# First graph layer placed inside the bodies of the attention and gated pipeline, its rows turned by DMA

## The chip, the cores and the metric

The kernel runs on one core of one Trainium2 chip. The metric is device microseconds for one execution: 1496.31 us before the change, the median of three runs (1495.99 to 1500.7). All times below are in microseconds (us) unless marked ns.

## The reference

`x` is 64 graphs x 128 nodes x 256 features; four layers each add to it. Every layer starts from `h = relu(layernorm(x))`.

```python
h = relu(layernorm(x)); x = x + gat(h)      # first layer
h = relu(layernorm(x)); x = x + attention(h)  # 8 heads, masked by adj
h = relu(layernorm(x)); x = x + gated(h)    # 3 GRU-like steps over adj
h = relu(layernorm(x)); x = x + (adj @ h) @ W3 + b3

def gat(h):
    wh = h @ W
    e = leaky_relu(wh @ a1 [:, None] + wh @ a2 [None, :], 0.2) * adj
    return elu(softmax(e) @ wh + beta * wh)
```

## The kernel before, in words

`x` stays in SBUF as `x_res`, nodes on the 128 partitions. The 64 graphs are worked on in 16 groups of 4. Each float32 operand of a product is split in two float16 parts (HI, LO), and a product is three passes (`product`, line 61): ScalarE copies or casts the HI part, VectorE or GpSimd subtracts it for the LO part. So most results take the path TensorE, ScalarE, VectorE or GpSimd, TensorE.

There are four blocks, one after another, with a barrier of all engines between two: `load_constants` (weights, split), `gat_layer` (first layer), `attention_and_gates` (second and third), `conv_layer` (fourth). Each engine has its own instruction list, in the order written by hand; semaphores tie the lists together, and an instruction that waits holds back all behind it on its engine.

`gat_layer` is a pipeline of five stages; group i is loaded and normed while group i-4 is finished. Its rows are turned by TensorE: 4 transposes of the probabilities and 8 of the normed rows for each group (lines 516 and 523), with the results in five PSUM tensors of its own.

`attention_and_gates` runs bodies. Body d works on group d's gated steps, on the attention of group d+2 (four graphs, one after another), on the projections q, k, v of group d+3 (`front`) and on the norm of group d+4 (`norm`). A body has three slots, each with one gated step and, beside it, the "side" pieces 0 to 8: even ones score a graph, odd ones mix the graph before and project (`score_graph`, `others`). Bodies -4 to -1 come ahead of the first gated step: body -4 norms group 0, body -3 projects it, bodies -2 and -1 do the attention of groups 0 and 1. There the PSUM banks `a_ps` and `gate_ps` and the buffers of the gated steps stand unused. Here rows are turned by DMA (`dma_start_transpose`) that SyncE issues, one after another, in its own written order.

The lines that the profile's rows name: 421 subtracts the row maximum (GpSimd), 480 is the first layer's exponential, 448 and 450 take its product `wh` out of PSUM (ScalarE), 486 and 492 are its ELU's two passes on ScalarE, 434 and 416 its two additions to `x_res` (GpSimd), 366 its mask product (VectorE); 1194 and 1203 are the attention's exponential and cast, 1074 its LO part on GpSimd, 865 the norm's scaling on VectorE, 1381 the scoring of a graph.

## Time and profile before

| | |
|---|---|
| median of three runs | 1496.31 us |
| the profiled execution | 1495.08 us |
| its span, first to last instruction | 1493.2 us |
| mean granted TensorE clock | 0.948 of full speed |
| TensorE busy | 80% of the span |
| VectorE busy | 69% |
| ScalarE busy | 58% |
| GpSimd busy | 56% |

The time is the execution's; the span is what the trace covers, 1.9 us less in the profiled execution. Stages differ: the busy share over the whole span says little about one of them. A window row gives the busy time of each engine in a stretch. A row of the timeline gives the start, the duration (of a merged run: from the first start to the last end) and, in brackets, how long the engine had been idle before and what ended that.

### The profile page before, as it was taken

The numbers are of one execution on the slowest core, as the hardware profiler recorded it, in microseconds if no ns is written. First come the engines' busy times: TensorE is split into PE (matmuls) and PEld (weight loads), VectorE is DVE, ScalarE is ACT, GpSimd is POOL, SyncE is SP. The second block draws the span as 40 slices with busy tenths as digits, with TensorE's granted clock in tenths as the row PEclk, the third lists the DMA queues.
The fourth block names the chain that finished last, engine by engine and source line by source line (L and its number), as shares of the span: only waits on it lengthen the run. The fifth ranks groups of instructions, "written<-read, shape, count | busy, mean of one in ns | idle before, by whom it ended". The sixth has DMA issues, their size and how long they took to land. (4 is left out here: it accounts for less than half of the span.)

```text
span 1493.2 us, 30740 instructions
## 1 busy us (share of the span) xinstructions
PE 1196.5 (80%) x10406; PEld 707.0 (47%) x10406; DVE 1031.8 (69%) x2806; ACT 872.3 (58%) x1771; POOL 838.6 (56%) x779
## 2 busy tenths in 40 slices
PE   0777772555798989999898999989898999995476
PEld 0555551233454555455455545545554554542465
DVE  6788984456658686685768668576776655542897
ACT  1676772444575666657566665757566574442574
POOL 3365663144555666555566655566665566442585
PEclk9998996766999999999999999999999999998799
DMA  4420000244364434534433453443345443110022
GB/s 141 133 71 0 0 1 15 46 75 83 57 100 75 68 65 79 83 65 82 79 65 64 80 82 65 82 79 65 64 79 92 69 68 68 29 29 15 29 97 101
DMA packets 322419, 98.44 MB, mean 66 GB/s; under 512 B 301936, under 2 KB 322160, under 8 KB 322288
## 3 DMA queue, kind: packets, MB, share of 16 engines
q1 hardware_dynamic: 322288, 96.70, 34.1%
q8 instruction: 81, 1.33, 0.4%
q14 instruction: 50, 0.41, 0.1%
HBM read 12.79 MB, written 8.39 MB: 14 GB/s over the span
## 5 line engine op out<-in xcount | busy, mean ns | idle before, releaser
L61 PE MATMUL mid_gate_ps<-mid_aT,w_split 128*128 128x512 f16 x1152 | 261.9, 380 | 28.0 <-ACT mid_r L1163 27.5
L1052 POOL TENSOR_TENSOR mid_rh<-mid_r,mid_rh 128x512 f16<-128x512 f32 x96 | 109.6, 1162 | 140.9 <-ACT mid_rh L1169 140.9
L61 PEld LDWEIGHTS mid_gate_ps<-mid_aT,w_split 128*128 128x128 f16 x1152 | 107.9, 98 | 167.9 <-ACT mid_r L1163 42.5
L916 DVE CUSTOM_DVE_ANT_0 mid_score<-mid_side_ps,mask_bias 128x128 f32<-128x128 f32 x512 | 114.2, 285 | 89.6 <-PE mid_side_ps L1381 66.9
L1074 POOL TENSOR_TENSOR mid_prob<-mid_score,mid_prob 128x512 f16<-128x512 f32 x128 | 153.2, 1217 | 25.5 <-ACT mid_prob L1203 25.5
L1194 ACT ACTIVATE mid_score<-mid_score,mid_row_min 128x128 f32<-128x128 f32 x512 | 160.5, 391 | 11.2 <-DVE mid_row_min L916 11.1
L1041 POOL TENSOR_TENSOR mid_new<-mid_new,mid_h 128x512 f32<-128x512 f32 x96 | 121.7, 1280 | 46.6 <-ACT mid_new L1148 46.0
L1046 POOL TENSOR_TENSOR mid_hT<-mid_h,mid_hT 128x512 f16<-128x512 f32 x64 | 72.7, 1157 | 133.7 <-ACT mid_hT L1158 133.7
L61 PE MATMUL mid_a_ps<-mid_aT,w_split 128*128 128x512 f16 x576 | 134.1, 383 | 11.5 <-DVE x_res L905 11.5
L61 PE MATMUL mid_a_ps<-mid_rh,w_split 128*128 128x512 f16 x576 | 132.3, 379 | 4.3 <-POOL mid_rh L1052 4.3
L61 PE MATMUL mid_gate_ps<-mid_hT,w_split 128*128 128x512 f16 x576 | 133.9, 383 | 0.0
L878 DVE TENSOR_TENSOR mid_aT<-mid_a_ps,mid_aT 128x512 f16<-128x512 f32 x96 | 64.8, 689 | 88.0 <-ACT mid_aT L1153 88.0
L61 PE MATMUL mid_side_ps<-mid_att_hT,w_split 128*128 128x512 f16 x384 | 97.2, 407 | 23.4 <-DMA mid_att_hT<-mid_att_rows 19.8
L1169 ACT CAST mid_rh<-mid_r 128x512 f16<-128x512 f32 x96 | 57.3, 616 | 96.2 <-DVE mid_r L885 96.2
L1148 ACT ACTIVATE mid_new<-mid_a_ps,bias_h 128x512 f32<-128x512 f32 x96 | 64.4, 682 | 62.1 <-PE mid_a_ps L61 62.1
L1080 POOL TENSOR_TENSOR mid_mixed_split<-mid_mixed,mid_mixed_split 128x256 f16<-128x256 f32 x64 | 47.3, 739 | 91.9 <-ACT mid_mixed_split L1210 91.9
L935 DVE TENSOR_TENSOR x_res<-x_res,mid_side_ps 128x256 f32 (+1 forms) x64 | 26.7, 417 | 99.6 <-PE mid_side_ps L61 99.2
L61 PE MATMUL mid_a_ps<-adjT,mid_rows 128*128 128x128 f16 x1152 | 75.8, 223 | 21.1 <-DMA mid_rows<-mid_hT 12.6
L61 PEld LDWEIGHTS mid_a_ps<-mid_rh,w_split 128*128 128x128 f16 x576 | 55.4, 98 | 75.2 <-POOL mid_rh L1052 10.1
L61 PEld LDWEIGHTS mid_a_ps<-mid_aT,w_split 128*128 128x128 f16 x576 | 54.5, 99 | 76.2 <-DVE x_res L905 15.6
L885 DVE SCALAR_TENSOR_TENSOR mid_r<-mid_r,mid_h 128x512 f32<-128x512 f32 x96 | 75.0, 818 | 20.8 <-ACT mid_r L1163 20.8
L893 DVE SCALAR_TENSOR_TENSOR mid_new<-mid_z,mid_new 128x512 f32<-128x512 f32 x96 | 72.5, 794 | 15.6 <-POOL mid_new L1041 15.6
(145 smaller groups left out, 2679.6 us busy)
## 6 DMA issues: line engine op xcount, KB each, us to landing
x_res<-in_x SPq DMA_DIRECT2D x16, 512.0 KB, 3.8
out<-x_res SPq DMA_DIRECT2D x16, 512.0 KB, 2.9
raw_weights<-in_weights SPq DMA_DIRECT2D x1, 3328.0 KB, 15.0
mid_probT<-mid_prob SPq DMA_TRANSPOSE x64, 4.6
mid_mixedT<-mid_mixed_split SPq DMA_TRANSPOSE x64, 2.5
rows<-in_rows SPq DMA_DIRECT2D x1, 512.0 KB, 4.1
mid_rows<-mid_hT SPq DMA_TRANSPOSE x32, 5.1
raw_weights<-in_weights SPq DMA_DIRECT2D x1, 256.0 KB, 2.8
```

Source lines behind the costliest of these rows:

```text
L61: last = pe.matmul(out, stationary(a, c), moving(b, c), start=start and c == 0 and n == 0, stop=stop and c == chunks - 1 and n == len(PART ...
L878: dve.tensor_tensor(aT[:, LO, c, :], a_ps[:, c, :], aT[:, HI, c, :], ALU.subtract).then_inc(a_lo, 1)
L885: dve.scalar_tensor_tensor(r[:, c, :], r[:, c, :], 1.0, step.st.h[:, c, :], ALU.add, ALU.mult).then_inc(rh_full, 1)
L893: dve.scalar_tensor_tensor(new[:, c, :], z[:, c, :], 1.0, new[:, c, :], ALU.add, ALU.mult).then_inc(gated_ready, 1)
L916: last = dve.tensor_tensor_reduce(score[x.parity][:, 4 * h + i, :], side_ps[:, i, nodes(h)], k.mask_bias[:, 0, :], -scale, FAR, ALU.add, A ...
L1041: pool.tensor_tensor(new[:, c, :], new[:, c, :], step.st.h[:, c, :], ALU.subtract).then_inc(change_ready, 1)
L1046: pool.tensor_tensor(step.st.hT[:, LO, c, :], step.st.h[:, c, :], step.st.hT[:, HI, c, :], ALU.subtract).then_inc(h_lo, 1)
L1052: pool.tensor_tensor(rh[:, LO, c, :], r[:, c, :], rh[:, HI, c, :], ALU.subtract).then_inc(rh_lo, 1)
L1074: pool.tensor_tensor(prob[x.parity][:, LO, heads(h), :], score[x.parity][:, heads(h), :], prob[x.parity][:, HI, heads(h), :], ALU.subtract ...
L1148: act.activation(new[:, c, :], a_ps[:, c, :], ACT.Tanh, bias=k.bias_h[:, c:c + 1]).then_inc(new_ready, 1)
L1169: act.copy(rh[:, HI, c, :], r[:, c, :]).then_inc(rh_hi, 1)
L1194: last = act.activation(score[x.parity][:, i, :], score[x.parity][:, i, :], ACT.Exp, scale=-1.0, bias=row_min[:, x.parity, i:i + 1])
```

## The change

`gat_layer` is gone, with its block and its barrier. `attention_and_gates` is now `graph_layers` and starts at body -7 instead of -4. In each slot of bodies -7 to -1 every engine also gets pieces of the first layer: slot n (0 is the first slot of body -6) norms group n+1 (`norm`), computes edges, exponentials and `wh` of group n-1 (`mid`) and finishes group n-2 (`back`). Body -7 only norms group 0; the last group is finished in body -1's third slot, and every engine waits for it ahead of body 0 (`gat_over`).

The pieces use the gated layer's storage: `wh_ps` is `a_ps`, edges and the mixed rows share the two halves of `gate_ps`; `h_full` is `new`, `wh` is `aT`, `beta_wh` is `z`, the edges are `r`, the probabilities and their turned form are the two halves of `rh`, `y` and `y_exp` are the two states `h`. The rows of the norm are cast on ScalarE, their LO part is made on GpSimd, and both they and the probabilities are turned by a DMA. Masking and the row maximum are one instruction for each graph (`tensor_tensor_reduce`), the maximum is subtracted inside ScalarE's exponential, the leak is taken on ScalarE. VectorE adds the positive part of the ELU to `x_res`, GpSimd the exponential part; the -1 of the ELU moves into `attn_bias`. The loads of `x` run four ahead on four semaphores, and two of them stand ahead of the large weight load.

The diff, cut (lines joined and indentation taken back; the branch's `g` is told behind it). The order is SyncE, VectorE, GpSimd, ScalarE, TensorE; in a slot `gat_first`, `gat_second` and `gat_third` stand at the places that the text above and the last hunk show, between the attention's pieces.

```diff
+    for g in range(2):
+        load_x(sp, dram, k, g)
     sp.dma_start(raw[:, 2:RAW_SLOTS, :], view[:, 2:RAW_SLOTS, :]).then_inc(weights_in, 16)
-
-    sp.dma_start(k.x[:, group(0), :], dram["x"].rearrange("b n d -> n b d")[:, group(0), :]).then_inc(k.x_in, 16)
+    for g in range(2, X_LOADS):
+        load_x(sp, dram, k, g)
...
     step(dve.tensor_tensor(k.attn_bias[:, 0, :], crow[:], rows[:, ROWS["bo"], :], ALU.add))
+    step(dve.tensor_scalar(k.attn_bias[:], k.attn_bias[:], -1.0, None, ALU.add))
...
-def gat_layer(nc, sem, dram, k):
...
+def graph_layers(nc, sem, dram, k):
...
+edge = [r[:, j, :].rearrange("p (b n) -> p b n", b=GROUP) for j in range(2)]
+gat_prob, gat_probT = (rh[:, j].rearrange("p a (b n) -> p a b n", b=GROUP) for j in range(2))
+gat_att = [gate_ps[:, 1 - i, :].rearrange("p (b f) -> p b f", b=2) for i in range(2)]
+edge_ps = gate_ps[:, 0, :].rearrange("p (b n) -> p b n", b=GROUP)
...
+class Gat:
+    def __init__(self, n):
+        def one(g):
+            return g if 0 <= g < GROUPS else None
+        self.norm, self.mid, self.back = one(n + 1), one(n - 1), one(n - 2)
 class Body:
     def __init__(self, pairs, d):
         g = At(pairs, d)
         self.g = g
+        first = isinstance(g.index, int) and g.index < 0
+        self.gat = [Gat((d - GAT_START) * 3 + slot) for slot in range(3)] if first else [None] * 3
+        self.opening = isinstance(g.index, int) and g.index == 0
...
+def gat_over(eng, now):
+    if now.opening:
+        eng.wait_ge(gat_done, GROUPS)
 def pipeline(eng, body):
-    for d in range(-4, 2):
+    for d in range(GAT_START - 1, 2):
...
+    def gat_turns(e):
+        if e.mid is not None:  # g = e.mid
+            if g > 0:
+                sp.wait_ge(mixed_in, 2 * g)
+            sp.wait_ge(gat_prob_lo, g + 1)
+            sp.dma_start_transpose(gat_probT.rearrange("p a b n -> p (a b) n"), gat_prob.rearrange("p a b n -> p (a b n)")).then_inc(gat_probT_in, 16)
+        if e.norm is not None:  # g = e.norm
+            if g > 1:
+                sp.wait_ge(wh_ready, 2 * (g - 1))
+            sp.wait_ge(gat.rows_lo, g + 1)
+            sp.dma_start_transpose(streams[g % 2].hT[:].rearrange("p a c (b n) -> p (a c b) n", b=GROUP), gat_rows.rearrange("p a t -> p (a t)")).then_inc(gat_hT_in, 16)
+        g = e.n + X_LOADS
+        if X_LOADS <= g < GROUPS:
+            sp.wait_ge(k.x_in[g % X_LOADS], g // X_LOADS * 16)
+            load_x(sp, dram, k, g)
...
+    def gat_first(e):
+        if e.back is not None:  # g = e.back
+            dve.wait_ge(edge_exp, g + 1)
+            dve.reduce_sum(row_sum[:], edge[g % 2], AX).then_inc(sum_ready, 1)
+        if e.norm is not None:  # g = e.norm
+            dve.wait_ge(k.x_in[g % X_LOADS], (g // X_LOADS + 1) * 16)
+            dve.wait_ge(gat.moments_ready, g * GROUP)
+            for b in range(GROUP):
+                dve.bn_stats(gat.stats[:, b, :], k.x[:, g * GROUP + b, :]).then_inc(gat.stats_ready, 1)
+            dve.wait_ge(gat.stats_ready, (g + 1) * GROUP)
+            dve.wait_ge(gat.rstd_step, 4 * g)
+            for b in range(GROUP):
+                dve.bn_aggr(gat.moments[:, b, :], gat.stats[:, b, :]).then_inc(gat.moments_ready, 1)
+        if e.back is not None:  # g = e.back
+            dve.wait_ge(sum_ready, g + 1)
+            dve.wait_ge(y_ready, g * GROUP)
+            dve.reciprocal(gat_inv[:], row_sum[:]).then_inc(gat_inv_ready, 1)
+        if e.mid is not None:  # g = e.mid
+            dve.wait_ge(edge_leak, g + 1)
+            dve.tensor_tensor(edge[g % 2], edge[g % 2], edge_ps, ALU.max).then_inc(edge_ready, 1)
+            dve.wait_ge(edge_ready, g + 1)
+            dve.wait_ge(edge_exp, g)
+            for b in range(GROUP):
+                last = dve.tensor_tensor_reduce(edge[g % 2][:, b, :], edge[g % 2][:, b, :], k.mask[:, 0, :], 1.0, -FAR, ALU.mult, ALU.max, row_max[:, b, :])
+            last.then_inc(edge_masked, 1)
+            dve.wait_ge(edge_masked, g + 1)
+            dve.tensor_scalar(row_max[:], row_max[:], -1.0, None, ALU.mult).then_inc(max_ready, 1)
+    def gat_second(e):
+        if e.back is not None:  # g = e.back
+            dve.wait_ge(gat_inv_ready, g + 1)
+            dve.wait_ge(beta_ready, 2 * (g + 1))
+            if g > 0:
+                dve.wait_ge(y_neg, g)
+                dve.wait_ge(x_relu, g)
+            for b in range(GROUP):
+                if b % 2 == 0:
+                    dve.wait_ge(mixed_in, 2 * g + b // 2 + 1)
+                dve.scalar_tensor_tensor(y[:, b, :], gat_att[b // 2][:, b % 2, :], gat_inv[:, b:b + 1], beta_wh[:, b, :], ALU.mult, ALU.add).then_inc(y_ready, 1)
+        if e.mid is not None:  # g = e.mid
+            for i in range(2):
+                h = slice(2 * i, 2 * i + 2)
+                dve.wait_ge(wh_hi, 2 * g + i + 1)
+                dve.wait_ge(beta_ready, 2 * g + i + 1)
+                dve.tensor_tensor(wh[:, LO, h, :], wh_ps[:, h, :], wh[:, HI, h, :], ALU.subtract).then_inc(wh_lo, 1)
+        if e.back is not None:  # g = e.back
+            dve.wait_ge(y_ready, (g + 1) * GROUP)
+            xg = k.x[:, g * GROUP:(g + 1) * GROUP, :]
+            dve.scalar_tensor_tensor(xg, y, 0.0, xg, ALU.max, ALU.add).then_inc(x_relu, 1)
...
         if now.norm:
+            if now.gat[2]:
+                dve.wait_ge(gat_done, now.norm.index + 1)
...
+    def gat_rstd(e):
+        if e.norm is not None:  # g = e.norm
+            pool.wait_ge(gat.moments_ready, (g + 1) * GROUP)
+            pool.tensor_tensor(gat.var_eps[:], gat.moments[:, :, 1], k.eps[:], ALU.add).then_inc(gat.rstd_step, 1)
+            pool.wait_ge(gat.rstd_step, g * 4 + 1)
+            pool.wait_ge(gat_full, g * GROUP)
+            pool.tensor_tensor(gat.rstd[:], gat.var_eps[:], k.minus_half[:], ALU.pow).then_inc(gat.rstd_step, 1)
+            pool.tensor_tensor(neg_mean[:], gat.moments[:, :, 0], k.minus_one[:], ALU.mult).then_inc(gat.rstd_step, 1)
+            pool.wait_ge(gat.rstd_step, g * 4 + 3)
+            pool.tensor_tensor(neg_mean[:], neg_mean[:], gat.rstd[:], ALU.mult).then_inc(gat.rstd_step, 1)
+    def gat_low(e):
+        if e.mid is not None:  # g = e.mid
+            pool.wait_ge(gat_prob_hi, g + 1)
+            pool.tensor_tensor(gat_prob[:, LO], edge[g % 2], gat_prob[:, HI], ALU.subtract).then_inc(gat_prob_lo, 1)
+        if e.norm is not None:  # g = e.norm
+            pool.wait_ge(gat.rows_hi, g + 1)
+            pool.tensor_tensor(gat_rows[:, LO, :], h_full, gat_rows[:, HI, :], ALU.subtract).then_inc(gat.rows_lo, 1)
+        if e.back is not None:  # g = e.back
+            pool.wait_ge(x_relu, g + 1)
+            pool.wait_ge(y_exp_ready, g + 1)
+            xg = k.x[:, g * GROUP:(g + 1) * GROUP, :]
+            pool.tensor_tensor(xg, xg, y_exp, ALU.add).then_inc(gat_done, 1)
...
+    def gat_first(e):
+        if e.mid is not None:  # g = e.mid
+            act.wait_ge(edge_sum, g + 1)
+            if g > 1:
+                act.wait_ge(gat_prob_lo, g - 1)
+                act.wait_ge(sum_ready, g - 1)
+            act.activation(edge[g % 2], edge_ps, ACT.Identity, scale=LEAK).then_inc(edge_leak, 1)
+        if e.norm is not None:  # g = e.norm
+            act.wait_ge(gat.rstd_step, 4 * (g + 1))
+            act.wait_ge(gat.rows_lo, g)
+            for b in range(GROUP):
+                act.activation(h_full[:, b * FEATURES:(b + 1) * FEATURES], k.x[:, g * GROUP + b, :], ACT.Relu, scale=gat.rstd[:, b:b + 1], bias=neg_mean[:, b:b + 1]).then_inc(gat_full, 1)
+    def gat_second(e):
+        if e.mid is not None:  # g = e.mid
+            act.wait_ge(max_ready, g + 1)
+            for b in range(GROUP):
+                last = act.activation(edge[g % 2][:, b, :], edge[g % 2][:, b, :], ACT.Exp, bias=row_max[:, b, :])
+            last.then_inc(edge_exp, 1)
+            act.wait_ge(edge_exp, g + 1)
+            act.wait_ge(gat_probT_in, 16 * g)
+            act.copy(gat_prob[:, HI], edge[g % 2]).then_inc(gat_prob_hi, 1)
+            act.wait_ge(mixed_in, 2 * g)
+            for i in range(2):
+                h = slice(2 * i, 2 * i + 2)
+                act.wait_ge(wh_ready, 2 * g + i + 1)
+                act.copy(wh[:, HI, h, :], wh_ps[:, h, :]).then_inc(wh_hi, 1)
+                act.wait_ge(y_ready, g * GROUP)
+                act.activation(beta_wh[:, h, :], wh_ps[:, h, :], ACT.Identity, scale=k.beta[:, 0:1]).then_inc(beta_ready, 1)
+        if e.norm is not None:  # g = e.norm
+            act.wait_ge(gat_full, (g + 1) * GROUP)
+            act.wait_ge(gat_hT_in, 16 * g)
+            act.copy(gat_rows[:, HI, :], h_full).then_inc(gat.rows_hi, 1)
+    def gat_third(e):
+        if e.back is not None:  # g = e.back
+            act.wait_ge(y_ready, (g + 1) * GROUP)
+            act.wait_ge(gat_done, g)
+            act.activation(y_exp, y, ACT.Relu, scale=-1.0).then_inc(y_neg, 1)
+            act.wait_ge(y_neg, g + 1)
+            act.activation(y_exp, y_exp, ACT.Exp, scale=-1.0).then_inc(y_exp_ready, 1)
...
+    def gat_first(e):
+        if e.mid is not None:  # g = e.mid
+            hT = gat_hT[g % 2]
+            pe.wait_ge(gat_hT_in, 16 * (g + 1))
+            pe.wait_ge(edge_ready, g)
+            if g > 1:
+                pe.wait_ge(y_ready, (g - 1) * GROUP)
+            product(pe, gate_ps[:, 0, :].rearrange("p (b n) -> p b n", b=GROUP), lambda a, c: k.attn_vecs[:, a, 1, c, :], lambda m, c: hT[:, m, :, c, :], stop=False, loose=True)
+            for b in range(GROUP):
+                last = product(pe, edge_ps[:, b, :], lambda a, c: hT[:, a, b, c, :], lambda m, c: k.attn_vecs[:, m, 0, c, :], start=False, loose=True)
+            last.then_inc(edge_sum, 1)
+        if e.back is not None:  # g = e.back
+            pe.wait_ge(gat_probT_in, 16 * (g + 1))
+            pe.wait_ge(wh_lo, 2 * (g + 1))
+            pe.wait_ge(y_ready, g * GROUP)
+            for b in range(GROUP):
+                if b == 2 and e.mid is not None:
+                    pe.wait_ge(edge_ready, e.mid + 1)
+                last = product(pe, gat_att[b // 2][:, b % 2, :], lambda a, c: gat_probT[:, a, b, :], lambda m, c: wh[:, m, b, :], chunks=1)
+                if b % 2:
+                    last.then_inc(mixed_in, 1)
+    def gat_second(e):
+        if e.mid is not None:  # g = e.mid
+            hT = gat_hT[g % 2]
+            pe.wait_ge(wh_lo, 2 * g)
+            pe.wait_ge(beta_ready, 2 * g)
+            for b in range(GROUP):
+                last = product(pe, wh_ps[:, b, :], lambda a, c: hT[:, a, b, c, :], lambda m, c: k.w[:, m, SPLIT["gat"] + c, :])
+                if b % 2:
+                    last.then_inc(wh_ready, 1)
...
+            if e:
+                gat_first(e)
             if step:
                 neighbours(step)
                 gate_from_h(step)
@@ -1453,6 +1472,8 @@
             if ended:
                 turn(ended, now.vacated)
             side(slot * 3 + 1)
+            if e:
+                gat_second(e)
             if step:
                 candidate(step, ended)
...
```

In each engine's slot the pieces stand as follows. TensorE: `gat_first`, side piece, side piece, `gat_second`, side piece. ScalarE: in slot 1 the cast of graph 0's probabilities, the exponential of graph 1's first half and `project_high` of q stand between `gat_first` and `gat_second`, the second half of graph 1 and its cast between `gat_second` and `gat_third`. GpSimd: `gat_rstd` opens the slot, `gat_low` ends it, behind `prob_low` and `mixed_low` of the attention. VectorE: the masks of the slot's graph stand ahead of `gat_second` in slots 0 and 2, behind it in slot 1.

## Rows read from the trace of the kernel before

**Rows 1.** The page's line of TensorE's granted clock, 40 slices of 37.3 us:

```profile
PEclk9998996766999999999999999999999999998799
```

**Rows 2.** Windows by stage: start:end and length, busy us by engine, PEclk, DMA:

```profile
0.00:33.80 33.80, 1.46 (x6) 0.73 (x6) 22.74 (x50) 6.67 (x11) 11.09 (x11) 1.00 0.47 146
33.80:246.40 212.60, 143.04 (x1248) 112.20 (x1248) 173.85 (x368) 141.34 (x240) 123.24 (x112) 0.94 0.13 38
246.40:275.70 29.30, 10.30 (x48) 4.92 (x48) 11.72 (x36) 5.72 (x10) 2.43 (x4) 0.73 0.09 18
275.70:311.60 35.90, 18.50 (x192) 9.83 (x192) 20.44 (x90) 18.11 (x48) 11.23 (x11) 0.65 0.28 54
311.60:352.50 40.90, 23.29 (x264) 13.80 (x264) 24.52 (x105) 20.11 (x53) 16.36 (x18) 0.67 0.43 78
```

**Rows 3.** First layer, ScalarE's exponential in the timeline, first and last of 14:

```profile
61.02 0.62 ACT L480 ACTIVATE gat_prob<-gat_e_leaky 128x512 f32<-128x512 f32 x1
...
217.93 0.63 ACT L480 ACTIVATE gat_prob<-gat_e_leaky 128x512 f32<-128x512 f32 x1 [2.94 <-POOL gat_e_leaky L421]
```

**Rows 4.** Setup: DMA issues (KB, us to landing) and VectorE's timeline:

```profile
raw_weights<-in_weights SPq DMA_DIRECT2D x1, 3328.0 KB, 15.0
...
19.45 10.82 DVE L156 SCALAR_TENSOR_TENSOR w_split<-raw_weights,w_split 128x512 f16<-128x512 f32 x7 [1.88 <-ACT w_split L200]
```

**Rows 5.** Timeline of the first group's norm, GpSimd then ScalarE:

```profile
36.45 0.20 POOL L231 TENSOR_TENSOR gat_var_eps<-gat_moments,eps 128x4 f32<-128x4 f32 x1 [6.73 <-DVE gat_moments L225]
...
38.30 2.07 ACT L473 ACTIVATE gat_normed<-x_res,gat_neg_mean,gat_rstd 128x256 f32<-128x256 f32 x4 [12.61 <-POOL gat_neg_mean L241]
```

**Rows 6.** Timeline of ScalarE, the first and second layer's passes:

```profile
219.57 0.69 ACT L448 ACTIVATE gat_beta_wh<-gat_wh_ps,beta 128x512 f32<-128x512 f32 x1 [1.01 <-DVE gat_y L387]
...
220.62 1.07 ACT L486 ACTIVATE gat_y_neg<-gat_y 128x1024 f32<-128x1024 f32 x1
...
329.38 1.27 ACT L1194 ACTIVATE mid_score<-mid_score,mid_row_min 128x128 f32<-128x128 f32 x4
330.56 1.12 ACT L1203 CAST mid_prob<-mid_score 128x512 f16<-128x512 f32 x2
```

**Rows 7.** Timeline of GpSimd and of VectorE's statistics:

```profile
244.04 2.34 POOL L416 TENSOR_TENSOR x_res<-x_res,gat_y_exp 128x1024 f32<-128x1024 f32 x1 [0.20 <-POOL x_res L434]
...
312.39 2.27 POOL L1074 TENSOR_TENSOR mid_prob<-mid_score,mid_prob 128x512 f16<-128x512 f32 x2 [2.95 <-ACT mid_prob L1203]
...
153.57 1.39 DVE L221 BATCH_NORM_STATS2 gat_stats<-x_res 128x6 f32 x4
```

**Rows 8.** Timeline, VectorE's mask product and GpSimd's addition, two groups:

```profile
157.82 2.35 POOL L434 TENSOR_TENSOR x_res<-x_res,gat_y 128x1024 f32 x1
157.89 2.83 DVE L366 TENSOR_TENSOR gat_e_leaky<-gat_e_leaky,mask 128x512 f32<-128x512 f32 x1
...
170.28 0.68 DVE L366 TENSOR_TENSOR gat_e_leaky<-gat_e_leaky,mask 128x512 f32<-128x512 f32 x1
170.34 2.83 POOL L434 TENSOR_TENSOR x_res<-x_res,gat_y 128x1024 f32 x1
```

**Rows 9.** Rows turned by DMA (issues, us to landing), by TensorE:

```profile
mid_att_hT<-mid_att_rows SPq DMA_TRANSPOSE x16, 4.4
...
168.56 1.04 PE L523 MATMUL gat_hT_ps<-identity,gat_normed 128*128 128x128 f32 x8
```

**Rows 10.** Timeline: scorings of two graphs in body -1; body 0's first row:

```profile
313.06 0.83 PE L1381 MATMUL mid_side_ps<-mid_kT,mid_qT 32*128 32x128 f16 x24 [5.83 <-issue]
...
319.29 0.83 PE L1381 MATMUL mid_side_ps<-mid_kT,mid_qT 32*128 32x128 f16 x24 [1.23 <-DVE mid_mixed L927]
...
352.54 1.28 DVE L953 TENSOR_TENSOR mid_v<-mid_side_ps,mid_v 128x512 f16<-128x512 f32 x2
```

**Rows 11.** Timeline of VectorE, the norm's scaling in two bodies:

```profile
272.40 1.38 DVE L865 TENSOR_SCALAR mid_normed<-x_res,mid_att_moments,mid_att_rstd 128x256 f32<-128x256 f32 x4 [1.52 <-POOL mid_att_rstd L1069]
...
345.74 4.83 DVE L865 TENSOR_SCALAR mid_normed<-x_res,mid_att_moments,mid_att_rstd 128x256 f32<-128x256 f32 x4
```

407 lines of the change are left out of this document (138 added, 269 removed).

## The prediction

> **What bounds the kernel now.** I first read the page's clock line [rows 1]: the clock is at nine tenths or more but for slices 7 to 10 (some 260 to 370 us) and a dip near the end. The windows by stage [rows 2] say what lies there. The setup takes 33.8 us. The first layer takes 212.6 us with VectorE busy for 173.9 (82%) and TensorE for 143.0. Bodies -4 and -3 take 29.3 us, body -2 35.9, body -1 40.9; in these three windows no engine is busy for more than 60% and TensorE's clock is 0.65 to 0.73. They wait on handoffs: one graph's round, from one scoring to the next, is 319.29 - 313.06 = 6.2 us, for 0.8 us of scoring [rows 10]. From the end of the setup to the start of body 0 (VectorE's `v_low` at 352.5) it is 318.7 us. The change touches this stretch and the setup; all behind 352.5 stays as it was, and I cost it at nothing.
>
> The first layer's rhythm is read from its exponential [rows 3]: 13 periods from 61.0 to 217.9 us, 12.07 us for each group.
>
> **The setup.** Two loads of 512 KB now go ahead of the 3328 KB of weights. By the weights' own pace (15.0 us, 222 KB/us) that is 4.6 us; the work behind them hangs on them, as VectorE's low parts start with a wait for ScalarE's casts of the weights [rows 4]. Bounds 0 (they land beside the small loads) and 4.6; I take 4.5, as the queue is one. Setup ends at 38.3.
>
> **A slot with nothing but the first layer.** Let T be the start of the exponential in a slot. ScalarE: four exponentials 1.3, cast of the probabilities 0.55, two pairs of `wh` and `beta_wh` at 1.05 a pair (219.57 to 220.62, between which one of each stands), cast of 1024 columns 0.95 (under two of 512, which took 1.12) [rows 6]: the rows' HI part is there at T+4.9. GpSimd: the rows' LO part 2.3 (two instructions of 512 took 2.27), to T+7.2; then the ELU's addition, 2.35 [rows 7], to T+9.6. Only then comes the next slot's `gat_rstd`, the four small steps, 38.30 - 36.45 = 1.85, to T+11.4, and ScalarE's four norm activations, 2.1 [rows 5], which stand ahead of the next exponential: T+13.5. VectorE's moments are ready earlier: product's LO part to T+4.7, addition of the positive part 1.2, sum 0.7, statistics 1.4 [rows 7] and moments 0.5, T+8.5. TensorE is no bound at either clock level, nor is the turning by DMA: the probabilities' LO part (T+3) plus 4.4 us [rows 9] is T+7.4, and TensorE wants them at about that time.
>
> VectorE's addition of the positive part reads two tensors in SBUF, and GpSimd's LO part starts within it. What such a pair does is seen in two groups of the old layer [rows 8]: with GpSimd's addition 0.07 us ahead, VectorE's 0.68 us product took 2.83; with VectorE 0.06 ahead, GpSimd's 2.35 took 2.83. Here VectorE starts first by 0.3 us, and GpSimd loses what is left, about 0.6. I take 14.1 us for a slot; bounds are 12.1 (today's rhythm) and 15.7 (VectorE second: 2.2 us later, so moments at T+10.7 and the mask's products blocked too). The slot is thus slower than a group today: ScalarE and GpSimd work in one ring, because the norm's scale waits behind the previous slot's two long GpSimd instructions.
>
> The Trainium skill, "SBUF — State Buffer", § Who interferes with whom, states that a VectorE instruction with two SBUF inputs and a GpSimd instruction that reads SBUF exclude each other, and that issue order decides who blocks; by that rule every slot has at least one such meeting (14.1 or 15.7), without it a slot would be 13.5. The trace agrees: 2.83 against 0.68 us [rows 8].
>
> **The sum up to body -2.** First norm: in the old trace its activations end 6.6 us after 33.8 [rows 5], so 44.9 here; rows' cast and LO part 3.4 to 48.3, turned at 52.8. Second norm: 48.3 + 1.85 + 2.1, then the wait for the first turning, LO part ready at 56.2. Third: +1.85 + 2.1, first exponential at 60. The next slot has no addition: +11.7 + 0.3, T = 72 for group 1. Six slots of 14.1 lead to T = 156.6 for group 7, the third slot of body -4. There the attention's norm comes in behind: its scaling took 1.38 us alone and 4.83 beside GpSimd work [rows 11], then casts and LO parts, ahead of the next slot's statistics. I take +3.4 (between 2 and 5): 17.5. In body -3 the q projection's casts stand between norm and exponential: 15.5; k only fills idle time: 14.2; the third slot has the norm again, and `v_low` of 1.28 [rows 10] ahead of the statistics: 18.8. T of body -2's first slot is 222.6, and body -2 began 6 before it: 216.6. Old: 275.7.
>
> **Bodies -2 and -1.** Body -2 has 18.1 us of ScalarE work [rows 2] plus three full groups at 10.1 (the terms above, with leak and ELU): 48.5 us, and the in-order lists add waits. Slot 0 to 1: `wh` waits behind the masking of graph 0, then one exponential stands between, GpSimd is free at T+12.8, norm done at T+16.8, then cast, exponential and q's casts, 3.7: 21. Slot 1 to 2: on GpSimd the LO part of graph 1's probabilities (ready at T+9, to T+11.3) now stands ahead of the three first layer instructions (5.8, to T+17), norm to T+21, cast 1.1: 22. From there to the body's end 14: graph 3 waits for the turned probabilities (GpSimd at +12.4, +4.4 us, then attention product), `wh` waits behind graph 3's masks, then the norm's scaling. Body -2: 6 + 21 + 22 + 14 = 63, against 35.9. Body -1 has no norms of the first layer and two groups in the middle stage: to the first exponential 4; to the second 27.5, because the first layer's LO part stands on GpSimd behind `mixed_low`, which waits for graph 0's round (+13.4), then 4.4 us of turning, product, and the round and projection of q behind it; to the end 31 by the same pattern, the last turning included. 62.5, with handoffs 64. Body 0 would start at 216.6 + 63 + 64 = 343.6, and it waits for the last addition of the first layer, at the end of slot 2 on GpSimd, 2: 345.6. Bounds of the pair: 93 (ScalarE's 48.5 and the old body's pace for the last) and 145.
>
> Sum: 345.6 - 352.5 = -6.9 us. On the profiled execution's 1495.08 that gives 1488.2, on the median 1496.31 (1.2 more) 1489.4; I say 1490.
>
> What the turning costs: eight TensorE transposes took 1.04 us, one DMA 4.4 us [rows 9]. In the plain slots it is off the ring; in bodies -2 and -1 it is on the path three times, some 10 us, priced above. The Trainium skill, "VectorE: DVE Perf Modes", § Rules for kernel authors, advises TensorE for a 128x128 transpose where PSUM will do and the DMA path otherwise. By the rule the change gives away latency, in this trace 3.4 us a time; with TensorE's way kept the sum would be about 10 us lower. The trace agrees with the rule, but PSUM has no free bank here.
>
> **Rivals.** *The gaps take it in* (0.2). Bodies -2 and -1 cover 77 us, at most 60% busy, and ScalarE's work there would fit in 93. For it: those gaps are handoffs [rows 10], and other work can stand in them. Against: the lists are fixed, and each wait above is for a piece written ahead. Price: 127 becomes 95 to 105, so 22 to 32 us less: 1458 to 1468.
>
> *The ring of ScalarE and GpSimd is longer than I count* (0.33), the case on the other side. Place: `gat_rstd` behind the long GpSimd instructions, with the shared access [rows 8]. My sums add durations and count little for the handoffs between engines; 7% more on the 127 us of the merged bodies would alone be 9 us. If VectorE comes second in the meetings, the slots take 15.7 rather than 14.1. Over ten plain slots that is 16 us, and it decides from 14.8 on. With half of that in the merged bodies also, +16 to +24 on 1490: 1506 to 1514. For it: the old layer's VectorE product was blocked in some groups and not in others. Against: here VectorE has a start of 0.3 us.
>
> *The layers don't overlap* (0.05): bodies -4 and -3 are hidden (29 us), but the slower slots (2 x 16) and the setup eat it, and nothing else moves: 1496 to 1502.
>
> **How the numbers follow.** Forecast 0.42 (its own range 1478 to 1500), the others as given. Faster by over 0.3% (4.5 us, about what a measurement of this kernel can tell from no change) is most of the forecast and the first rival: 0.3 + 0.2 = 0.5. Within 0.3%: 0.09 of the forecast, 0.02 of the last, 0.04 of the ring: 0.15. Slower: 0.35. The range, 1462 to 1514, leaves out the ends of the first two rivals.
>
> **What would show it.** Right: setup's end near 38; ScalarE's exponentials of groups 2 to 7 14 us apart, with its idle time ahead of the norm activations ended by GpSimd; GpSimd's rows LO part above 2.3 us; body -2 near 217, body 0 near 346; from there the same 1143 us to the end. Wrong: a rhythm of 12 or of 16; bodies -2 and -1 in under 110 us (first rival); idle time of TensorE there ended by something other than the turnings and masks; any stretch behind body 0 that differs by over 3 us.

## The result and the profile after

The changed kernel takes 1495.02 us (median of 20 executions, 1490.11 to 1497.57) against 1497.46 for the kernel before, timed beside it (20 executions, 1495.51 to 1501.88). The ratio is 0.9982, 95% interval 0.9975 to 0.9989. So the change makes the kernel 2.7 us faster by the ratio (0.0018 of 1497.5; the medians differ by 2.4), where 6.9 us were forecast. That is within the 0.3% that was called no change. A second, identical build of the changed kernel, the control of the experiments, gave 0.9992 [0.9982, 1.0002], which can't be told from no gain at all.

The two lines of the page first, as [rows 1]: the granted clock in 40 slices, of the kernel after.

```profile
PEclk9977787777999999999999999999999999998799
```

Slices 3 to 10 now stand at 0.7 to 0.8, where before only 7 to 10 were that low or lower (0.6 to 0.7). The windows by stage, as [rows 2] (start:end and length, busy us of each engine, clock, DMA share, GB/s): setup, plain slots, bodies -4 and -3, body -2, body -1.

```profile
0.00:36.30 36.30, 1.46 (x6) 0.74 (x6) 23.03 (x51) 6.68 (x11) 11.09 (x11) 1.00 0.58 179
36.30:154.80 118.50, 72.41 (x516) 51.15 (x516) 71.56 (x233) 72.81 (x133) 63.49 (x64) 0.81 0.43 92
154.80:217.00 62.20, 37.99 (x282) 25.98 (x282) 46.61 (x111) 40.69 (x74) 32.17 (x27) 0.81 0.43 89
217.00:286.30 69.30, 42.00 (x390) 26.92 (x390) 45.45 (x170) 46.13 (x99) 34.56 (x32) 0.77 0.37 71
286.30:354.90 68.60, 37.54 (x372) 24.38 (x372) 45.20 (x150) 35.31 (x79) 26.66 (x23) 0.75 0.29 55
```

The first layer no longer has an engine that is busy for 82%. In the plain slots none passes 62% (ScalarE, 72.8 of 118.5), in bodies -2 and -1 none 67%; VectorE has 75% in bodies -4 and -3. So no engine is full over a whole stage; what sets the time are waits between engines, and in one part a single engine that has a gapless stretch of work (below).

The stages are read from two marks: the start of ScalarE's first layer exponential (T in the prediction, L1073 here), and VectorE's `v_low`, which opens a body. "After" is the profiled execution, "control" that of the second build, all in us:

| | forecast | after | control |
|---|---|---|---|
| end of the setup | 38.3 | 36.3 | |
| T of group 1 | 72 | 69.7 | 69.2 |
| plain slot | 14.1 | 14.2 | 14.2 |
| T of group 7 | 156.6 | 154.8 | 154.3 |
| the four slots behind it | 17.5, 15.5, 14.2, 18.8 | 19.4, 15.3, 14.5, 20.6 | 19.4, 15.3, 14.5, 20.6 |
| body -2 begins | 216.6 | 217.0 | 216.5 |
| its parts: to T, T to T, T to T, to its end | 6, 21, 22, 14 | 7.6, 21.5, 20.7, 19.7 | 7.5, 20.6, 22.2, 19.4 |
| body -1's: to T, T to T, to its end | 4, 27.5, 31 | 5.1, 30.2, 33.4 | 5.1, 28.4, 33.1 |
| handoffs, wait for the last addition | 1.5, 2 | in the parts | in the parts |
| body 0 begins | 345.6 | 354.9 | 352.9 |

Before, body 0 began at 352.5 [rows 10]. It now begins 0.4 to 2.4 us later, and the part behind it is 1.1 to 1.5 us shorter (1493.2 - 352.5 = 1140.7 before, 1494.5 - 354.9 = 1139.6 after, 1492.1 - 352.9 = 1139.2 in the control). The two profiled spans of the changed kernel differ by 2.4 us, nearly the gain itself, so the 2.7 us stand on the ratio, not on these spans. Nor can the shorter part behind body 0 be put down to the change: its code is the same in every kernel below, and in one profile of each it took 1135.9 to 1140.6 us. In these traces, then, the stretch that the change touches gained nothing.

**A plain slot.** The timeline of the kernel after, from one lower part of the rows to the next exponential (start, us, engine, operation; in brackets the idle time before and what ended it):

```profile
102.80 1.21 DVE L701 SCALAR_TENSOR_TENSOR x_res<-mid_h,x_res 128x1024 f32<-128x1024 f32 x1
103.10 2.90 POOL L951 TENSOR_TENSOR mid_rows<-mid_new,mid_rows 128x1024 f16<-128x1024 f32 x1 [1.91 <-ACT mid_rows L1089]
105.96 2.35 POOL L957 TENSOR_TENSOR x_res<-x_res,mid_h 128x1024 f32<-128x1024 f32 x1
107.00 1.45 DVE L671 CUSTOM_DVE_ANT_0 mid_r<-mid_r,mask 128x128 f32<-128x128 f32 x1
108.26 0.25 POOL L935 TENSOR_TENSOR mid_gat_var_eps<-mid_gat_moments,eps 128x4 f32<-128x4 f32 x1
108.39 0.28 DVE L671 CUSTOM_DVE_ANT_0 mid_r<-mid_r,mask 128x128 f32<-128x128 f32 x1
110.24 2.07 ACT L1065 ACTIVATE mid_new<-x_res,mid_gat_neg_mean,mid_gat_rstd 128x256 f32<-128x256 f32 x4 [4.68 <-POOL mid_gat_neg_mean L941]
112.22 1.26 ACT L1073 ACTIVATE mid_r<-mid_r,mid_gat_row_max 128x128 f32<-128x128 f32 x4
```

This is the ring as it was worked out: VectorE's positive part starts 0.3 us ahead of GpSimd's L951, which takes 2.90 us; then L957, and only then the next group's reciprocal deviation (L935), for which ScalarE stands idle for 4.68 us. VectorE's first mask product, 0.28 us when alone, takes 1.45 because L957 has started 1.04 us before it.

**The end of body -2**, where the forecast had 14 us, in the kernel after: from the exponential at 266.69 to `v_low` at 286.34.

```profile
266.69 1.27 ACT L1073 ACTIVATE mid_r<-mid_r,mid_gat_row_max 128x128 f32<-128x128 f32 x4
269.03 1.40 DVE L704 BATCH_NORM_STATS2 mid_att_stats<-x_res 128x6 f32<-128x256 f32 x4
269.17 0.86 PE L63 MATMUL mid_side_ps<-mid_v,mid_probT 128*128 128x33 f16 x24 [2.02 <-DVE mid_row_min L769]
269.87 5.28 PE L63 MATMUL mid_a_ps<-w_split,mid_hT 128*128 128x256 f16 x24
270.93 1.66 DVE L688 SCALAR_TENSOR_TENSOR mid_h<-mid_gate_ps,mid_gat_inv,mid_z 128x256 f32<-128x256 f32 x4
271.06 0.20 POOL L961 TENSOR_TENSOR mid_att_var_eps<-mid_att_moments,eps 128x4 f32<-128x4 f32 x1 [6.79 <-DVE mid_att_moments L712]
272.31 2.49 POOL L984 TENSOR_TENSOR x_res<-x_res,attn_bias 128x512 f32<-128x512 f32 x2
272.69 0.58 ACT L1082 CAST mid_aT<-mid_a_ps 128x512 f16<-128x512 f32 x1 [4.07 <-PE mid_a_ps L63]
274.76 2.28 POOL L970 TENSOR_TENSOR mid_prob<-mid_score,mid_prob 128x512 f16<-128x512 f32 x2
276.99 1.17 POOL L947 TENSOR_TENSOR mid_rh<-mid_r,mid_rh 128x512 f16<-128x512 f32 x1
277.08 2.15 DVE L701 SCALAR_TENSOR_TENSOR x_res<-mid_h,x_res 128x1024 f32<-128x1024 f32 x1
278.10 3.12 POOL L951 TENSOR_TENSOR mid_rows<-mid_new,mid_rows 128x1024 f16<-128x1024 f32 x1
279.73 4.65 DVE L718 TENSOR_SCALAR mid_normed<-x_res,mid_att_moments,mid_att_rstd 128x256 f32<-128x256 f32 x4
281.18 2.39 POOL L957 TENSOR_TENSOR x_res<-x_res,mid_h 128x1024 f32<-128x1024 f32 x1
284.47 1.15 ACT L1050 ACTIVATE mid_att_rows<-mid_normed 128x512 f16<-128x512 f32 x2 [2.79 <-DVE mid_normed L718]
286.34 1.28 DVE L806 TENSOR_TENSOR mid_v<-mid_side_ps,mid_v 128x512 f16<-128x512 f32 x2
```

Two waits that a plain slot doesn't have are visible on ScalarE: 4.07 us for `wh` (in `a_ps`), which stands on TensorE behind graph 3's attention products and so behind its masks, and 2.79 us for the norm's scaling (L718), which takes 4.65 us beside two GpSimd instructions, against 1.38 alone [rows 11]. These two are the suspects of the experiments on this part.

GpSimd's rows show a third. It waits 6.79 us for VectorE's moments of the attention's norm, and from then on, 271.06 to 283.57 (281.18 + 2.39), it works for 12.5 us without a gap: first 5.9 us for the attention (the reciprocal deviation, the bias, the LO part of the probabilities: L961, L965, L984, L970), then the first layer's three instructions L947, L951 and L957. VectorE's scaling, held up beside them, ends 0.8 us later, and `v_low` stands behind it and the lower parts.

### The profile page after: what moved, and what is told of

Same layout as the page of the kernel before. It is cut to its first block and busy times, and to the rows that moved or that the text cites. A ratio compares the mean times of both kernels' runs of the same rounds, so it can differ in the third digit from the quotient of the medians.

```text
span 1494.5 us, 29958 instructions
## 1 busy us (share of the span) xinstructions
PE 1192.7 (80%) x10214; PEld 695.2 (47%) x10214; DVE 1009.5 (68%) x2871; ACT 882.8 (59%) x1803; POOL 842.3 (56%) x779
## 5 line engine op out<-in xcount | busy, mean ns | idle before, releaser
L970 POOL TENSOR_TENSOR mid_prob<-mid_score,mid_prob 128x512 f16<-128x512 f32 x128 | 153.2, 1218 | 27.8 <-ACT mid_prob L1160 27.8
L1105 ACT ACTIVATE mid_new<-mid_a_ps,bias_h 128x512 f32<-128x512 f32 x96 | 64.4, 682 | 62.8 <-PE mid_a_ps L63 62.8
L63 PE MATMUL mid_gate_ps<-mid_aT,mid_rh 128*128 128x256 f16 x192 | 35.7, 341 | 72.8 <-DVE mid_r L667 42.7
L63 PE MATMUL mid_a_ps<-adjT,mid_rows 128*128 128x128 f16 x1152 | 75.9, 223 | 20.1 <-DMA mid_rows<-mid_hT 12.4
L63 PEld LDWEIGHTS mid_a_ps<-mid_aT,w_split 128*128 128x128 f16 x576 | 54.4, 98 | 75.3 <-DVE x_res L758 14.5
```

Of the source, the lines that this page charges most:

```text
L63: last = pe.matmul(out, stationary(a, c), moving(b, c), start=start and c == 0 and n == 0, stop=stop and c == chunks - 1 and n == len(PART ...
L970: pool.tensor_tensor(prob[x.parity][:, LO, heads(h), :], score[x.parity][:, heads(h), :], prob[x.parity][:, HI, heads(h), :], ALU.subtract ...
L1105: act.activation(new[:, c, :], a_ps[:, c, :], ACT.Tanh, bias=k.bias_h[:, c:c + 1]).then_inc(new_ready, 1)
```

## Experiments

Unless said otherwise each is one edit of the changed kernel, timed in rounds beside the kernel before; the ratio is to the kernel before, so the changed kernel itself is 0.9982 (control 0.9992).

### The plain slot: shared access and ring

The positive part ahead of `wh`'s lower parts on VectorE, so that it doesn't meet GpSimd's L951:

```diff
 ...
+dve.scalar_tensor_tensor(xg, y, 0.0, xg, ALU.max, ALU.add).then_inc(x_relu, 1)
 for i in range(2):  # lower parts of wh
...
-dve.scalar_tensor_tensor(xg, y, 0.0, xg, ALU.max, ALU.add).then_inc(x_relu, 1)
```

> VectorE's addition of the ELU's positive part goes ahead of wh's LO parts, into the 4.3 us for which VectorE is idle there. Theory, that this addition and GpSimd's LO part of the rows exclude each other on a shared access: GpSimd's instruction falls from 2.90 to 2.12 us, the plain slot from 14.18 to 13.4 us, and over 11 slots ahead of body -2 the start of body -2 moves by 8 to 9 us earlier; total 8 to 10 us faster than the changed kernel (1485 to 1487). Rival, that GpSimd's instruction is long for its shape (one of 1024 columns): it stays 2.9 us, the slot 14.2 us, total within 2 us of the changed kernel.

Measured 1483.11 us, ratio 0.9911 [0.9894, 0.9928]. The slot is 13.43 us, and L951 is back at its own length:

```profile
101.48 2.13 POOL L951 TENSOR_TENSOR mid_rows<-mid_new,mid_rows 128x1024 f16<-128x1024 f32 x1 [1.91 <-ACT mid_rows L1089]
```

2.90 - 2.13 = 0.77 us is what the meeting cost, and 14.18 - 13.43 = 0.75 is what the slot lost: the ring passes it on whole.

GpSimd's exponential part behind the next slot's reciprocal deviation instead of ahead of it:

```diff
 def gat_low(e):
     ...
-    pool.tensor_tensor(xg, xg, y_exp, ALU.add).then_inc(gat_done, 1)
 gat_rstd(now.gat[i])
+gat_add(now.gat[i].n - 3)    # the same addition, for the group before
```

> GpSimd's addition of the exponential part moves behind the next slot's four small norm steps. Theory, that the ring is ScalarE, GpSimd's rows LO part, GpSimd's addition, GpSimd's norm steps, ScalarE's norm: the slot falls by up to 2.35 us, to between 12.2 and 13 us, body -2 starts 13 to 22 us earlier, total 1475 to 1484. Rival, that VectorE's moments and masks bind as soon as GpSimd is early, because the addition now meets the mask's two-input products: the slot falls by under 0.8 us, total 1487 to 1494.

Measured 1480.87 us, ratio 0.9890 [0.9873, 0.9906], slot 12.25 us. The addition now stands beside ScalarE's norm and not ahead of it:

```profile
103.23 0.20 POOL L935 TENSOR_TENSOR mid_gat_var_eps<-mid_gat_moments,eps 128x4 f32<-128x4 f32 x1 [0.42 <-DVE mid_gat_moments L658]
105.04 2.36 POOL L958 TENSOR_TENSOR x_res<-x_res,mid_h 128x1024 f32<-128x1024 f32 x1
105.12 2.08 ACT L1071 ACTIVATE mid_new<-x_res,mid_gat_neg_mean,mid_gat_rstd 128x256 f32<-128x256 f32 x4 [2.76 <-POOL mid_gat_neg_mean L941]
```

GpSimd now waits for the moments (0.42 us), as VectorE comes next: of the 2.35 us taken from the ring 1.93 arrive.

### The clock, the turning, the setup, the overlap

Sixteen products more on TensorE in each slot, ahead of its wait for the turned probabilities; their results are overwritten:

```diff
-pe.wait_ge(gat_probT_in, 16 * (g + 1))
 pe.wait_ge(wh_lo, 2 * (g + 1))
 pe.wait_ge(y_ready, g * GROUP)
+for _ in range(16): pe.matmul(gat_att[0][:, 0, :], attn_vecs..., w..., start=True, stop=True)
+pe.wait_ge(gat_probT_in, 16 * (g + 1))
```

> 16 extra products of 256 columns, whose results are overwritten, go ahead of TensorE's wait for the turned probabilities in each slot of bodies -7 to -1. Theory, that 8 to 10 us of bodies -2 and -1 are TensorE's products at the lower clock (edges took 5.2 us there against 3.0 in a plain slot): the clock in these bodies rises from 0.75 to 0.9 or more, they take 61 to 64 us each instead of 69, the plain slots stay at 14.2, total 1485 to 1489. Rival, that they lose by handoffs: the clock rises and the bodies stay within 2 us each, total 1492 to 1498.

Measured 1494.88 us, ratio 0.9978 [0.9965, 0.9991]. Windows, first of the control (five plain slots, body -2), then of this kernel (the same, and body -1):

```profile
83.40:154.30 70.90, 47.27 (x329) 32.85 (x328) 47.81 (x142) 47.16 (x86) 41.45 (x37) 0.74 0.45 94
216.50:286.30 69.80, 41.30 (x390) 26.71 (x390) 46.01 (x171) 46.35 (x99) 34.58 (x32) 0.79 0.37 70
```

```profile
84.60:155.50 70.90, 52.38 (x410) 38.52 (x408) 47.86 (x142) 47.12 (x87) 41.48 (x37) 0.86 0.46 97
217.70:288.30 70.60, 46.95 (x438) 31.53 (x438) 45.96 (x171) 46.34 (x99) 34.62 (x32) 0.79 0.36 70
288.30:353.80 65.50, 36.47 (x404) 25.74 (x404) 45.17 (x151) 35.28 (x79) 26.71 (x23) 0.79 0.32 57
```

Five plain slots take 70.9 us at a clock of 0.74 and at 0.86: there the clock sets nothing. In body -2 the clock did not rise (0.79 in both), so this run does not test that body. In body -1 it stood at 0.79 and the body took 65.5 us, against 0.76 and 66.6 us in the control; but the changed kernel's own two executions lie further apart (68.6 and 66.6). What the clock is worth in the merged bodies as a whole stays open. For the last part of body -2 these two executions tell it: the product h*W took 5.28 us there in the kernel after, at a granted clock of 0.50, and 4.13 in the control, at 0.65, and the part took 19.65 and 19.39 us. So of 1.15 us on TensorE 0.26 arrived at the body's end.

The first layer's probabilities used as they are, without the DMA that turns them, so that its results are those of the untransposed matrix. The turning of the normed rows stays:

```diff
-act.wait_ge(gat_probT_in, 16 * g)
+act.wait_ge(mixed_in, 2 * g)
-pe.wait_ge(gat_probT_in, 16 * (g + 1))
+pe.wait_ge(gat_prob_lo, g + 1)
-    lambda a, c: gat_probT[:, a, b, :]
+    lambda a, c: gat_prob[:, a, b, :]
-sp.dma_start_transpose(gat_probT, gat_prob)
```

> The first layer's probabilities are not turned: TensorE takes them as they stand as soon as GpSimd has the LO part (the layer's attention is thus computed with the untransposed matrix; the work is else the same), and SyncE issues 16 DMAs fewer. The prediction's price: the turning is on the path three times in bodies -2 and -1, 10 us; total 1484 to 1486. What the trace after says: TensorE's idle time ended by that DMA in these bodies is 3.5 us in two places; total 1490 to 1493. Plain slots stay at 14.2 in both.

Measured 1495.34 us, ratio 0.9990 [0.9975, 1.0004]; body 0 begins at 352.6, the control's at 352.9. The attention product of TensorE starts 1.5 us earlier, and its next half then waits longer for VectorE (rows of TensorE, first the control, then this kernel):

```profile
118.08 0.83 PE L63 MATMUL mid_gate_ps<-mid_aT,mid_rh 128*128 128x256 f16 x6 [2.58 <-DMA mid_rh<-mid_rh]
120.74 1.46 PE L63 MATMUL mid_gate_ps<-mid_aT,mid_rh 128*128 128x256 f16 x6 [1.83 <-DVE mid_r L667]
```

```profile
116.58 0.81 PE L63 MATMUL mid_gate_ps<-mid_aT,mid_rh 128*128 128x256 f16 x6 [1.25 <-issue]
120.63 1.46 PE L63 MATMUL mid_gate_ps<-mid_aT,mid_rh 128*128 128x256 f16 x6 [3.23 <-DVE mid_r L660]
```

The turning of the probabilities costs nothing that can be told in the plain slots (14.2 in both), nor in the merged bodies (136.2 us for the pair, 136.4 in the control).

All loads of `x` behind the weights (`for g in range(X_LOADS)` there, the loop ahead of them gone):

> All four first loads of x go behind the weight load, as the first one did before. Theory, that the setup hangs on the weights: its end moves from 36.3 back to 34.1 us (33.8 and 0.3 for the added subtraction on attn_bias) and everything behind it too, total 2 us less than the changed kernel, 1492 to 1494. Rival: group 0 of x lands too late for its statistics and the gain is lost, total within 1 us of the changed kernel.

Measured 1492.43 us, ratio 0.9979 [0.9968, 0.9989], which can't be told from the changed kernel's 0.9982. In the trace T of group 0 stands at 55.8 in place of 58.1, and body 0 begins at 351.0 in place of 352.9: the two early loads cost about 2 us.

`GAT_START = -8`, two bodies more ahead, so that the first layer is done when body -2 begins:

> The first layer starts at body -9, two bodies sooner, so its last group is finished in body -3 and bodies -2 and -1 have the attention alone. Theory, that a slot of the first layer inside bodies -2 and -1 costs about 60 us for 6 slots (68 + 68 us against 36 + 41 alone) and 14.2 us each in the open, 85 us less a little for the slots without norm: bodies -2 and -1 take 36 and 41 us again, body 0 starts at 370 to 376 us, total 1511 to 1518. Rival, that the overlap is worth nothing because the merged bodies are slow: total 1493 to 1500.

Measured 1504.45 us, ratio 1.0062 [1.0038, 1.0086]. Bodies -2 and -1 take 35.7 and 40.6 us, as before the change (35.9 and 40.9), the slots 14.2 up to 240 us, and body 0 begins at 362.5. That is 9.6 us later than in the control. The overlap of the last six slots is thus worth 9.6 us, less than expected: body -2 starts 69.7 us later (286.2 against 216.5), and the pair then needs 76.2 us instead of 136.4, 60.2 less.

### The three together

The first two edits and the setup's:

> The ELU's addition on VectorE early, GpSimd's addition behind the norm steps, loads of x behind the weights, all three together. If the gains belong to one ring they add only until the next chain binds: ScalarE exp to rows HI 4.9, LO part 2.1, norm steps 1.9, norm 2.1 and 0.2 of handoffs make 11.2 us; VectorE's own work is about 9. Expected slot 11.2 to 12.2 us (rival: the 12.25 of the run with GpSimd's order alone stays, because there it is masks blocked by GpSimd's addition that bind, and the two don't add), body -2 from 186 to 200 us, total 1465 to 1472 (rival 1477 to 1480).

Measured 1468.92 us, ratio 0.9824 [0.9801, 0.9847], slot 11.63 us. Bodies -2 and -1 take 71.9 and 62.8 us, 134.7 together against 136.4: of the 25.4 us that body 0 begins earlier, 23.7 are gained ahead of body -2. A new meeting appears in the slot, VectorE's negation of 128x4 row maxima beside GpSimd's addition:

```profile
99.66 2.35 POOL L956 TENSOR_TENSOR x_res<-x_res,mid_h 128x1024 f32<-128x1024 f32 x1
99.69 2.35 DVE L673 TENSOR_SCALAR mid_gat_row_max<-mid_gat_row_max 128x4 f32<-128x4 f32 x1
```

Four elements on each partition take as long as GpSimd's 1024: the instruction ends with the other engine's. In the kernel after, where nothing stands beside it, it takes 0.17 us.

### The end of body -2: scaling, TensorE's order, VectorE's order

First the scaling, made by ScalarE where the first layer runs beside it:

```diff
-    normalise(att, now.norm)                       # VectorE
+    act.activation(normed[:, b, :], x, ACT.Identity, scale=att.rstd[:, b:b + 1], bias=att_neg[:, b:b + 1])
```

> The changed kernel, with one part of it altered: in the four places where the attention's norm falls beside groups of the first layer, its scaling (x minus the mean, times the reciprocal deviation) is made by ScalarE as four activations with scale and bias, and not by VectorE's L718, which took 5.2 us there. GpSimd gets two operations on 128x4 more for the bias. Shared access theory (GpSimd's additions hold up the scaling, and that is why the last part of body -2 took 19.4 us and not 14): the two slots of 19.4 and 20.6 us become 15 to 17, bodies -2 and -1 lose 3 to 4 us each (69.8 to about 66, 66.6 to about 63), body 0 begins at 336 to 344 in place of 352.9, the kernel takes 1480 to 1488. Rival, the clock and the amount of work (what the scaling loses is hidden, the matrix engine and its clock of 0.77 set these bodies): bodies within 1 us of what they were, 1493 to 1497. Second rival (ScalarE has no room, the four activations of 0.5 us push its exponentials and relus back): bodies longer, 1497 to 1502.

Measured 1489.39 us, ratio 0.9951 [0.9935, 0.9968]. The slots of 19.4 and 20.6 become 17.7 and 18.9, 1.7 us each where 15 to 17 was expected, and body 0 begins at 350.3. But body -2 takes 69.2 us (69.8 in the control), its last part 18.5 (19.4). Net of the 2.06 us that ScalarE now spends on it, taking the scaling off VectorE is worth 1.7 us in each of these slots and 0.9 of the 5.4 us here.

Next the order on TensorE: `gat_second` (the products h*W) straight behind `gat_first`.

```diff
 gat_first(e)
+gat_second(e)
 side(slot * 3) ... side(slot * 3 + 1)
-gat_second(e)
```

> The changed kernel, with TensorE's product h*W of the first layer (a_ps, 24 matmuls) issued straight behind the first layer's mixing product in every slot, ahead of the attention's scores and mixing of that slot, instead of behind them. The plain slots have no attention and stay at 14.2 us. Order theory (body -2's last part is 5.4 us longer than a plain slot mainly since h*W stands behind attention products that wait for VectorE's masks; ScalarE waited 1.92, 2.65, 4.09, 4.24 and 0.74 us for a_ps in bodies -2 and -1): these waits shrink below 1 us each, body -2's last part 19.4 to 15-17, bodies -2 and -1 together 136.4 to about 128 (bounds 124 to 133, since part of it turns into later masks), body 0 at about 345, 1485 to 1491. Rival (VectorE's scaling alone is what comes last, and the attention's scores, now behind h*W, come later by its 3 to 4 us): bodies as before or up to 6 us longer, 1494 to 1501.

Measured 1497.08 us, ratio 1.0000 [0.9988, 1.0013]; last part 20.2 us. The expected gain did not come. Graph 3's scoring now stands behind h*W and starts 1.1 us behind the exponential instead of with it, and so VectorE's moments and GpSimd's gapless work begin 1.1 us later too. Both edits together:

> The changed kernel with both edits that concern the merged bodies: h*W early (as two runs before) and the attention's scaling on ScalarE (alone: 1489.4 us, body -2 still 69.2, its last part 18.5). Theory of two causes in series (the wait for h*W, then the scaling held by GpSimd): ScalarE's part behind its exponential in body -2 then runs without a stop, 1.9 + 12.4 us of its own work, so the last part of body -2 is 14 to 15.5, and the kernel 1480 to 1486. Rival (another wait takes their place, GpSimd's chain of 961 to 957 for one): last part 17 to 18.5, 1487 to 1491.

Measured 1488.34 us, ratio 0.9943 [0.9921, 0.9965]; last part 19.6 us, body -1 63.8 us. ScalarE's rows of this kernel show what became of its wait:

```profile
267.22 0.58 ACT L1098 CAST mid_aT<-mid_a_ps 128x512 f16<-128x512 f32 x1
272.64 0.69 ACT L1100 ACTIVATE mid_z<-mid_a_ps,beta 128x512 f32<-128x512 f32 x1 [4.84 <-DVE mid_h L690]
```

The wait for `a_ps` is gone and a wait as long stands one instruction later, for VectorE's `y` (L690, in `mid_h`). VectorE issues it behind graph 3's masks and the attention's statistics.

GpSimd's rows say why neither edit moved the end much. In each kernel of this table GpSimd works without a gap from its first step behind the moments to the end of the ELU's addition; times in us, from the exponential on:

| | GpSimd begins | its gapless work | from its end to `v_low` | last part |
|---|---|---|---|---|
| after | 4.4 | 12.5 | 2.8 | 19.7 |
| control | 4.4 | 12.6 | 2.4 | 19.4 |
| scaling on ScalarE | 4.5 | 12.9 | 1.1 | 18.5 |
| h*W early | 5.5 | 12.6 | 2.1 | 20.2 |
| both | 5.7 | 12.9 | 1.1 | 19.6 |
| VectorE's positive part first (1483.11 us) | 3.8 | 12.7 | 1.1 | 17.5 |

Taking the scaling off VectorE shortens only the end behind GpSimd, and early h*W only takes away waits of ScalarE, which is not the last one there. The edit that shortens the part most is the one made for the plain slots. No run takes work from GpSimd in this part, so what that would give is not measured.

The third edit, on top of both, puts VectorE's `gat_second` ahead of graph 3's masks and the statistics:

```diff
+if now.gat[2]:
+    gat_second(now.gat[2])
 if now.scored(3):
     mask(now.scored(3), 0)
 ...
     moments(att, now.norm)
-if now.gat[2]:
-    gat_second(now.gat[2])
```

> The changed kernel with h*W early and the attention's scaling on ScalarE (1488.3 us; body -2's last part 19.6 us), and a third edit in the third step of each body: VectorE makes the first layer's y, lower parts and x_relu addition ahead of graph 3's masks and of the attention's statistics, instead of behind them. In the kernel before this one ScalarE waited 4.84 us there for y (L690), which VectorE began at 270.95, 5.6 us behind the group's exponential. Order theory (VectorE's written order is what is left): y begins about 4.5 us earlier, ScalarE's wait goes, and the last part of body -2 falls to 15 to 17 (the masks and the statistics come 4 us later, and the scaling waits for these), kernel 1480 to 1486. Rival (the attention's own chain, masks to products to scaling, sets the end of the body whatever the first layer does): last part 19 to 21, 1488 to 1494.

Measured 1504.67 us, ratio 1.0034 [1.0017, 1.0050]. `y` begins 0.2 us behind the exponential, and the last part is 16.9 us, inside what the order theory expected. But the kernel is slower. The same edit holds in bodies -4 and -3 (slots of 22.4 and 23.6 us) and body -1 (71.1 us, against 63.8). The rows of body -2 show what is late now, the attention's statistics (7.6 us behind the exponential, 2.3 in the kernel after), and with them the scaling and GpSimd:

```profile
276.12 1.27 ACT L1089 ACTIVATE mid_r<-mid_r,mid_gat_row_max 128x128 f32<-128x128 f32 x4
276.35 1.65 DVE L690 SCALAR_TENSOR_TENSOR mid_h<-mid_gate_ps,mid_gat_inv,mid_z 128x256 f32<-128x256 f32 x4
283.71 1.40 DVE L706 BATCH_NORM_STATS2 mid_att_stats<-x_res 128x6 f32<-128x256 f32 x4
285.75 0.20 POOL L1039 TENSOR_TENSOR mid_att_neg<-mid_att_moments,minus_one 128x4 f32<-128x4 f32 x1 [12.19 <-DVE mid_att_moments L714]
287.54 2.08 ACT L1292 ACTIVATE mid_normed<-x_res,mid_att_neg,mid_att_rstd 128x256 f32<-128x256 f32 x4
294.11 2.12 POOL L954 TENSOR_TENSOR mid_rows<-mid_new,mid_rows 128x1024 f16<-128x1024 f32 x1
```

So the 16.9 us are no gain. GpSimd waits 12.19 us for the moments, and the first layer's L954, which in the other kernels stood ahead of `v_low`, starts at 294.11, behind it (293.05): the work has moved past the mark. From the last exponential of body -2 to the first of body -1 it is 25.5 us here, against 24.5 in the control, 23.0 with the scaling alone and 23.5 with both edits.

### The negation, and the merged bodies without the slots' stalls

These stand on the kernel with three edits (0.9824). First the scaling on ScalarE:

> The kernel with three edits (x_relu addition of VectorE ahead of the lower parts, GpSimd's last addition behind the next slot's reciprocal deviation, loads of x behind the weights; 1468.9 us) and the attention's scaling on ScalarE as in the run before. There VectorE's scaling took 2.93 us in two slots and 6.19 us in body -2. Shared access theory: each of the four places loses 2 to 4 us, 8 to 12 in sum less what the slots do not pass on: 1458 to 1464. Rival (another wait is as late in these slots): within 2 us of 1468.9.

Measured 1468.31 us, ratio 0.9805 [0.9786, 0.9823]: no gain that can be told, where 1458 to 1464 was expected. In two of the four places the scaling had not been held up as long (2.93 us), and ScalarE pays 2.06 us for it in each. On top of that, the negation as a tensor_tensor with a tile of -1, and as an activation:

```diff
-dve.tensor_scalar(row_max[:], row_max[:], -1.0, None, ALU.mult)
+dve.tensor_tensor(row_max, row_max, k.minus_one[:], ALU.mult)          # first kernel
+act.activation(row_max[:], row_max[:], ACT.Identity, scale=-1.0)       # second kernel
```

> The kernel before this one, and the negation of the row maxima (128x4) no longer as a tensor_scalar, which in the three-edit kernel took 2.35 us, just as long as the addition of GpSimd beside it, but as a tensor_tensor with a tile of -1. If only the tensor_scalar takes the access that the two engines share: negation 0.1 to 0.2 us, plain slots from 11.6 to about 9.5 (the exponential starts 2.2 us earlier, bounds 9.3 to 11.0 since ScalarE and TensorE come in next), 12 groups of the plain slots are 8 to 24 us, kernel 1440 to 1458. If a tensor_tensor of VectorE in float32 waits for that access just as well: negation 2.3 us again, kernel within 1.5 us of the kernel before this one.

> As the run before, but the negation is one activation of ScalarE (about 0.2 us, and no hop back to VectorE). It can't meet the shared access: negation under 0.3 us whatever the other run shows, plain slots 9.3 to 11.0, kernel 1440 to 1458. If the plain slot stays near 11.6, the wait on the negation was not what set the slot, and another one (the turning of group n+1's probabilities, or GpSimd's chain) is as late.

Measured 1464.49 us, ratio 0.9788 [0.9772, 0.9804], and 1468.56 us, ratio 0.9816 [0.9794, 0.9837]; slots 11.63 and 11.52 us. The rows, of the first and of the second kernel:

```profile
110.90 2.35 POOL L960 TENSOR_TENSOR x_res<-x_res,mid_h 128x1024 f32<-128x1024 f32 x1
110.93 2.34 DVE L675 TENSOR_TENSOR mid_gat_row_max<-mid_gat_row_max,minus_one 128x4 f32<-128x4 f32 x1
```

```profile
109.74 2.08 ACT L1083 ACTIVATE mid_new<-x_res,mid_gat_neg_mean,mid_gat_rstd 128x256 f32<-128x256 f32 x4 [1.77 <-POOL mid_gat_neg_mean L940]
111.73 0.19 ACT L1090 ACTIVATE mid_gat_row_max<-mid_gat_row_max 128x4 f32<-128x4 f32 x1
```

The tensor_tensor waits as the tensor_scalar did. The Trainium skill, "SBUF — State Buffer", § Who interferes with whom, says that a tensor_tensor with both inputs in SBUF contends with GpSimd's reads although it has no 2-port mode; the trace agrees, 2.34 us beside 2.35. The activation takes 0.19 us, and the slot stays within 0.1 us (11.63 and 11.52): the blocked negation alone did not set it. ScalarE is idle for 1.77 us of 11.5 in that slot and waits for GpSimd's reciprocal deviation. The first of the two kernels is the fastest measured here, but its lead over the others on this base (0.9788 against 0.9805 and 0.9816) is hardly more than the intervals.

Last, TensorE's early h*W on the three-edit kernel, and all edits together (with the third one of body -2):

> The three-edit kernel (x_relu addition first on VectorE, GpSimd's last addition behind the next reciprocal deviation, x behind the weights; 1468.9 us), with h*W issued early as in the run before. Order theory: bodies -2 and -1 (71.9 and 62.8 us there) lose about as much as there, 5 to 8 us: 1461 to 1464. Rival: 1468 to 1475.

> All edits together: the three of the three-edit kernel, scaling on ScalarE, the negation as tensor_tensor (1464.5 us up to here), h*W early and VectorE's y ahead of graph 3's masks. Order theory: bodies -2 and -1 lose 4 to 8 us of the 69.8 and 62.0 there: 1457 to 1461. Rival: 1464 to 1470.

Measured 1472.14 us, ratio 0.9830 [0.9807, 0.9852], and 1473.79 us, ratio 0.9845 [0.9824, 0.9866]. The first is the rival's case, the second is slower than its base (0.9788): in the second the pair takes 134.9 us (131.8 in its base), and body -2 begins at 198.2 (194.4). Here too the new order of body -2 gives nothing back.

## Why the prediction was right and wrong

**Setup.** +4.5 us were taken, +2.5 measured (33.8 to 36.3), with the weights' landing at 16.0 us in place of 15.0 [rows 4]: the two loads did not cost their own pace in full. Taking them back gave 2.2 us at T of group 0.

**The plain slots.** 14.1 forecast, 14.18 measured, with the parts as named: VectorE first by 0.3 us, GpSimd's L951 longer by 0.77 (0.6 was forecast), the reciprocal deviation behind the two long instructions. The two edits that take out one cause each confirm it, with 0.75 and 1.93 us a slot. T of group 7 was out by 1.8 us, from the setup and the start. In the two slots with the attention's norm the term that was too small is the scaling: +3.4 was taken, and they came out at 19.4 and 20.6, not 17.5 and 18.8, as VectorE's L718 took 5.2 us in each. With ScalarE in its place they lose 1.7 each. That ate what the setup had given: body -2 began at 217.0, forecast 216.6, a hit by errors that cancel: -1.8 us up to T of group 7, +3.8 in the four slots behind it, and -1.6 as body -2 began 7.6 and not 6 us ahead of its first exponential.

**Body -2: the step that failed.** "From there to the body's end 14" took 19.7 us (control 19.4). The 14 is about a plain slot's length. The sentence names three waits that are not in a plain slot, and none was added up; its own first term, turned probabilities at 12.4 + 4.4, lies behind 14 already. What it left out is GpSimd's list: the attention's instructions there, 5.9 us, stand ahead of the first layer's three, and only start when VectorE's moments are there, 4.4 us behind the exponential. 4.4 + 12.5 + 2.8 is the 19.7 that was measured. The waits that were named set little of it: without VectorE's scaling it is 0.9 us shorter, with early h*W it is not shorter, and with VectorE's order changed the work only moves into body -1. That the gapless work is the cause of the rest is read from the rows of six executions, not tested by a run that takes some of it out. The other miss in body -2 is its first part, 7.6 us for 6, which no run looked into.

**Body -1.** 4, 27.5 and 31 came out at 5.1, 28.4 to 30.2 and 33.1 to 33.4, 4.1 to 6.1 more, while the handoffs (1.5) and the wait for the last addition (2) need nothing of their own: 66.6 to 68.6 for 66. That addition ended at 350.44 + 2.38 = 352.82, and VectorE reached `v_low` only at 354.94, behind its own scaling (5.12 us) and lower parts:

```profile
347.85 5.12 DVE L718 TENSOR_SCALAR mid_normed<-x_res,mid_att_moments,mid_att_rstd 128x256 f32<-128x256 f32 x4
350.44 2.38 POOL L957 TENSOR_TENSOR x_res<-x_res,mid_h 128x1024 f32<-128x1024 f32 x1
```

So the pair took 136 to 138 us, where 63 + 64 + 2 = 129 were summed: 7.4 to 9 us more, against a forecast gain of 6.9, and 5.4 to 5.7 of it in the last part of body -2. Behind body 0 a change of nothing was forecast and 1.1 to 1.5 us less was measured, inside the spread of that part over the kernels here. So the sign of the result, a little faster, does not bear the sum out: body 0 began later than before, where 6.9 us earlier was forecast. (The pair's lower bound of 93 is not what its two terms give, 48.5 + 40.9 = 89.4; nothing measured comes near it.)

**The turning.** "On the path three times, some 10 us" was wrong. Without it body 0 begins 0.3 us earlier. The DMA of the probabilities takes 3.1 us from issue to landing, and not the 4.4 of the rows' DMA that was taken for it:

```profile
mid_rh<-mid_rh SPq DMA_TRANSPOSE x16, 3.1
```

Three microseconds on a chain whose next product waits for VectorE's part anyway are not on the path; they were counted in the merged bodies all the same. The Trainium skill, "VectorE: DVE Perf Modes", § Rules for kernel authors, advises TensorE for such a transpose. For the probabilities this case shows no price for going against it, as without their turning the time is the same; for the rows no run tells.

**The rivals.** The gaps did not take the first layer in: the pair took 136 to 138 us and not 95 to 105, with ScalarE busy for 46.1 of the 69.3 us of body -2. The longer ring did not occur in the plain slots (14.2, decided from 14.8 on); its second half, 7% on the merged bodies, has the size of what came: 136.4 / 129 is 6% more. But it spoke of handoffs all along the chain, and the excess stands for the most part in one place, so the size was met by luck. That the overlap is worth something is shown by the kernel without it, 9.6 us slower.

## What to carry to other kernels

Where two chains are laid into each other on engines that work their lists in order, a part has to be summed from each engine's own list there; a length borrowed from where one chain runs alone leaves out what the other chain puts ahead, here 5.9 us on GpSimd. Look for the engine that has no gap before you take away another one's waits. In a ring of engines, ask first which short instruction stands behind a long one that nobody needs yet: moving GpSimd's last addition by one place and VectorE's by another, and two loads behind a third, gave 24 to 25 us by the ratios (0.9824 against 0.9982 and 0.9992), many times what the change itself gave. Taking out a stall in a place where three lists wait for each other can move it; judge such edits by the whole time, not by the part, as a mark on one engine doesn't see the work that has moved past it on another.

## What the runs showed of the hardware

A VectorE instruction that meets a long one of GpSimd can pay for all that is left of the other's, however small it is itself: 128x4 elements took 2.35 us as tensor_scalar (0.17 alone) and 2.34 as tensor_tensor. The combined mask and maximum of two SBUF inputs is held up too (1.45 against 0.28), and the scaling of four graphs, four instructions, took 4.65 to 5.5 us beside a gapless chain of GpSimd instructions (1.38 alone) in the kernel after and the control. An instruction of GpSimd that overlaps with VectorE's 1.21 us addition grew from 2.13 to 2.90, and in the last part of body -2, where VectorE's addition ran against GpSimd's chain, one of GpSimd's instructions was about 1 us longer in each execution, but not the same one: L951 in the kernel after (3.12 for 2.1), L947 in the control (2.14 for 1.2). A rise of the granted clock from 0.74 to 0.86 left a slot bound by handoffs at 14.18 us.
